# Totals' terms on VectorE in PSUM, two late TensorE fillers, and a new order of one attention step

**Profile.** The page is one execution under the profiler, slowest core; times in us unless marked ns, Lnnn a source line. Parts: engine busy times, 40 slices in busy tenths (PEclk is TensorE's granted clock), DMA queues, the critical chain, the costliest instruction groups (busy, mean ns, idle before and its releaser), DMA issues.

```text
span 341.5 us, 6604 instructions; the slowest of 8 cores (338.1 to 341.5 us)
## 1 busy us (share of the span) xinstructions
PE 328.5 (96%) x2593; PEld 289.5 (85%) x2593; DVE 241.1 (71%) x385; ACT 211.2 (62%) x404; POOL 94.5 (28%) x111
## 2 busy tenths in 40 slices
PE   6997789999989999999999999999999999999996
PEld 6655678899977998899899899989989987788984
DVE  5867969487685589379568837937874867789913
ACT  4996676185893478188449718826864847668410
POOL 1999981022232141043024005102302312000000
PEclk9998999999999999999999999999999999999999
DMA  6990078967347236633723543572474243772203
GB/s 134 254 228 14 3 229 237 310 233 245 107 125 246 97 101 181 240 123 130 267 99 123 197 176 123 182 252 71 171 210 159 101 152 125 208 252 59 98 2 123
DMA packets 16863, 54.51 MB, mean 160 GB/s; under 512 B 2112, under 2 KB 3776, under 8 KB 16832
## 3 DMA queue, kind: packets, MB, share of 16 engines
q1 hardware_dynamic: 16016, 51.46, 47.8%
q0 software_dynamic: 816, 2.62, 2.4%
HBM read 50.93 MB, written 2.10 MB: 155 GB/s over the span
## 4 chain that ended last, share of the span: by engine, by line
PE 87%; ACT 5%; DVE 3%; issue 2%; DMA 1%; DVEq 0%; ACTq 0%
PE acc L1027 11%; PE acc L1025 11%; PE acc L1026 11%; PE proj L1025 10%; PE proj L1027 10%; PE proj L1026 10%; PE score L1150 4%; PE acc L1105 2%; PE acc L1109 2%; PE acc L1106 2%; PE turn L1159 2%; PE pair L808 2%; PE pair L815 1%; PE pair L774 1%; PE turn L1025 1%
## 5 line engine op out<-in xcount | busy, mean ns | idle before, releaser
L1439 DVE TENSOR_TENSOR wl<-raw,wh 128x1024 fp32r<-128x1024 f32 x90 | 108.0, 1220 | 14.6 <-ACT wh L1253 14.2
L1253 ACT ACTIVATE wh<-raw 128x1024 fp32r<-128x1024 f32 x90 | 93.0, 1055 | 22.0 <-PE acc L1027 17.7
L1025 PE MATMUL proj<-xh,wh 128*128 128x256 f32 x336 | 95.7, 285 | 0.0
L1026 PE MATMUL proj<-xl,wh 128*128 128x256 f32 x336 | 93.4, 278 | 0.0
L1027 PE MATMUL proj<-xh,wl 128*128 128x256 f32 x336 | 93.4, 278 | 0.0
L1026 PEld LDWEIGHTS proj<-xl,wh 128*128 128x128 f32 x336 | 63.4, 189 | 0.4
L1025 PEld LDWEIGHTS proj<-xh,wh 128*128 128x128 f32 x336 | 63.2, 188 | 0.4
L1027 PEld LDWEIGHTS proj<-xh,wl 128*128 128x128 f32 x336 | 63.3, 189 | 0.0
L1320 ACT ACTIVATE prob<-prob,stat 128x128 f32<-128x128 f32 x64 | 24.9, 391 | 50.4 <-DVE stat L1543 50.4
L981 POOL TENSOR_TENSOR rot<-rot,sin_by 128x256 f32<-128x256 f32 x40 | 34.9, 873 | 60.3 <-ACT rot L1314 60.1
L1025 PE MATMUL acc<-wh,oh 128*128 128x512 f32 x128 | 50.9, 398 | 0.0
(11 more groups left out here) (224 smaller groups left out, 505.1 us busy)
## 6 DMA issues: line engine op xcount, KB each, us to landing
raw<-in_stream SPq DMA_DIRECT2D x92, 512.0 KB, 4.6
qsc<-qsc SPq DMA_DIRECT2D x4, 256.0 KB, 6.2
h_rows<-hx POOLq DMA_DIRECT2D x8, 128.0 KB, 3.9
h<-h_rows POOLq DMA_DIRECT2D x2, 512.0 KB, 10.5
out<-h SPq DMA_DIRECT2D x3, 256.0 KB, 2.2
bias<-in_bias POOLq DMA_DIRECT2D x1, 512.0 KB, 13.8
out<-h SPq DMA_DIRECT2D x2, 128.0 KB, 1.9
steps<-in_steps SPq DMA_DIRECT2D x1, 192.0 KB, 4.3
```

The costliest lines, as they stand in the source:

```text
L1025: mm(out, wah, bh, start=start, stop=False)
L1026: mm(out, wah, bl, start=False, stop=False)
L1253: nc.scalar.activation(dst, src, ACT.Copy).then_inc(done, 1)
L1439: v.tensor_tensor(dst, src, hi.bitcast(F32), ALU.subtract).then_inc(done, 1)
```

**Old kernel.**

- median of three runs: 343.13 us
- profiled execution: its time: 343.28 us
- profiled execution: span of the slowest core: 341.5 us
- spans of the 8 cores: 338.1 to 341.5 us
- TensorE busy: 328.5 us (96%)
- VectorE busy: 241.1 us (71%)
- ScalarE busy: 211.2 us (62%)
- GpSimd busy: 94.5 us (28%)
- TensorE's share of the chain that ended last: 87%

**Reference program.**

```python
dtA = A * dt[:, None]                              # 128 steps x 64 states, complex
Cc = Bc * (x[..., 0] + 1j * x[..., 1]) * (jnp.exp(dtA) - 1.0) / A
h = 2.0 * einsum('chn,hnl->chl', Cc, exp(dtA[:, :, None] * arange(1024))).real   # [16, 128, 1024]

y = layernorm(h)
q, k, v = rope(y @ wq.T), rope(y @ wk.T), y @ wv.T # 32 query heads, 8 key/value heads of 128
h = h + softmax(mask + q @ k.T / sqrt(128)) @ v @ wo.T

y = layernorm(h)
out = h + y @ W.T + bias + sum_e w_e * (y @ A_e.T) @ Bf_e.T     # rank 16 each
```

**Patch.** Three things. (1) Two GpSimd multiplications and a subtraction on 128x128 elements go; VectorE multiplies the terms into a free part of PSUM, the second with its sign turned, and sums both in one reduction. `totals()` moves ahead of the wait for `w_turned`. (2) TensorE runs two fillers before `result(6)` and two after the last `pick`. (3) In attention step 0, ScalarE and VectorE take `probs_high(0)` / `probs_low(0)` and `attn_high(0)` / `attn_low(0)` earlier, and some splits of weights later; the number of splits stays.

```diff
+LATE_FILL = (2, 2)
...
+    terms_ps = pair_ps[3][:, 0, 0:2 * BPC * N].rearrange("q (i c n) -> q i c n", i=2, c=BPC)
...
             def totals():
-                dve.wait_ge(terms_ready, 1)
-                link(v.reduce_sum(total_ps, terms[:, 2], mybir.AxisListType.X))
+                dve.wait_ge(far_parts, 1)
+                dve.wait_ge(job_read, ROW_JOB + 2)
+                v.tensor_tensor(terms_ps[:, 0], f[:, 0], channels(far_re), ALU.mult)
+                link(v.scalar_tensor_tensor(terms_ps[:, 1], f[:, 1], -1.0, channels(far_im), ALU.mult, ALU.mult))
+                link(v.reduce_sum(total_ps, terms_ps.rearrange("q i c n -> q c i n"), mybir.AxisListType.XY))
                 v.tensor_copy(total_by[:], total_ps.unsqueeze(2).broadcast_to([P, BPC, NA])).then_inc(total_ready, 1)
...
+            totals()
             dve.wait_ge(w_turned, 1)
-            totals()
             left(0, 0)
...
-            link(g.tensor_scalar(far_re, far_re, -1.0, None, ALU.add))
-            g.tensor_tensor(terms[:, 0], f[:, 0], channels(far_re), ALU.mult)
-            link(g.tensor_tensor(terms[:, 1], f[:, 1], channels(far_im), ALU.mult))
-            g.tensor_tensor(terms[:, 2], terms[:, 0], terms[:, 1], ALU.subtract).then_inc(terms_ready, 1)
+            g.tensor_scalar(far_re, far_re, -1.0, None, ALU.add).then_inc(far_parts, 1)
...
             pick(4)
+            pe.wait_ge(left_parts, LEFT_COUNT[-1])
+            fill(LATE_FILL[0], 1)
             result(6)
             result(7)
             pick(5)
             pick(6)
             pick(7)
+            pe.wait_ge(row_dve, len(DVE_ROWS))
+            fill(LATE_FILL[1], 0)
... (ScalarE, step 0)
                     exps(1)
+                    probs_high(0)
                     rotate(nxt + 2)
-                    probs_high(0)
                     split()
-                    split()
+                    attn_high(0)
                     rotate(nxt + 3)
-                    attn_high(0)
-                    split()
                     split()
                     rotate(nxt + 4)
                     probs_high(1)
                     split()
+                    split()
                     attn_high(1)
-                    for _ in range(GQ - 3):
-                        split()
+                    split()
+                    split()
... (VectorE, step 0)
                     inverse(1)
+                    probs_low(0)
                     cosine_part(nxt + 2)
-                    probs_low(0)
-                    split()
                     roped(nxt + 2)
                     split()
+                    attn_low(0)
                     cosine_part(nxt + 3)
-                    attn_low(0)
+                    split()
                     roped(nxt + 3)
-                    split()
-                    split()
                     cosine_part(nxt + 4)
                     probs_low(1)
                     roped(nxt + 4)
                     split()
+                    split()
                     attn_low(1)
-                    for _ in range(GQ - 3):
-                        split()
+                    split()
+                    split()
```

More of the change, by code:

```diff
@@ L165, in s4d @@
     far = sb("far", [P, 8, N])
-    terms = sb("terms", [P, 3, BPC, N])
     groups, total_by = sb("groups", [P, S4, NG]), sb("total_by", [P, BPC, NA])
@@ L212, in s4d @@
     far_ready = sem("far_ready")
-    terms_ready, total_ready = sem("terms_ready"), sem("total_ready")
+    far_parts, total_ready = sem("far_parts"), sem("total_ready")
     means_ready, means_kept = sem("means_ready"), sem("means_kept")
```

**After the run.** The edit cost 0.95% of the run time.

The changed kernel takes 346.5 us, against 343.1 us before: a ratio of 1.0095, 95% interval 1.0072 to 1.0117. It is slower by 3.3 us (343.14 to 346.47), where 0.9 us less was forecast.

A forecast was written before the change was run, and what follows sets the result against it. From about 46 us on TensorE, busy nearly without a break, was taken to set the time. 343.1 - 1.1 (order of step 0) + 0 (totals) + 0.2 (fillers) = 342.2 us, expected between 340.9 and 343.6.

The forecast's parts named there:

- the 2.62 us in which VectorE had only waited: VectorE's wait for the turned weights, into which the totals move; this part of the change was given 0.
- GpSimd's earlier start: GpSimd starts its rows about 1 us earlier; no gain, as the last results do not wait for them.
- The new order of step 0: Attention step 0: high probabilities start 0.80 us earlier, two TensorE waits shrink or go; together -1.1 us.
- the two waits that went: TensorE, step 0: 0.90 us before attend(0), about 0.8 to go; 0.28 us before the probabilities' second turn, all to go.
- the splits moved back: Weight splits moved later in step 0 still come before TensorE needs their chunks, with half a microsecond at the tightest.
- The late fillers: Two before result(6) leave 0.1 to 0.2 us; two after the last pick fit TensorE's 0.52 us wait; together +0.2 us.
- The forecast worst case: Late splits at two chunks of step 0's output projection cost 2.4 us, fillers their full 1.1 us: 345.5 us.

**Why the prediction was wrong.**

**The main cause.** The change costs 3.3 us because VectorE's two new multiplications take 2.5 us each instead of 0.3. They run while GpSimd multiplies 128x1024 elements in 2.37 us a piece, and each ends just after one of those (23.91 and 26.28 us, behind 23.75 and 26.13). The change itself brought the two together: it freed GpSimd, which started these rows at 21.38 us, just when VectorE started on the totals. With GpSimd held back until the totals are done, the same two instructions took 0.30 and 0.29 us and the kernel 340.4 us; with the totals alone put back it took 340.2 us. So the new totals cost 6.3 us (346.5 - 340.2), with the rest of the change in place. With TensorE's standstill filled the kernel took 344.0 us: 2.5 us of the 6.3 are TensorE's clock, and the other 3.8 us mostly the late chain in the front, the means, the left factors and the rows behind them. Not every core pays each time: in the seven timed runs of the changed kernel 7 of 56 cores kept a mean clock of 0.999 or more and took 337.4 to 338.8 us, as little as with the totals put back. No timeline shows such a core, so it is open whether its multiplications were quick.

**The failed step.** The prediction put the totals into the 2.62 us in which VectorE had only waited, and gave that part 0. The idle time was there, but the two multiplications that were to fill it got no price. Just before, operations on 128x128 had taken 0.28 to 0.29 us, when GpSimd was on short operations of its own; these took 2.52 and 2.45 us. The trace before held the warning twice. In the first place, a VectorE and a GpSimd operation that overlap, both with two inputs in SBUF, already cost each other time there, as on core 0 (start, duration in us, engine, operation):

```profile
16.23 0.46 POOL L559 TENSOR_TENSOR f<-f 128x128 f32<-128x128 f32 x1
16.26 1.51 DVE L416 TENSOR_TENSOR qsc<-qsc,qmag 128x1024 f32<-128x1024 f32 x1 [1.28 <-ACT qsc L623]
16.65 1.44 POOL L560 TENSOR_TENSOR f<-f 128x128 f32<-128x128 f32 x1
```

The GpSimd operation that started under the VectorE one took 1.44 us instead of 0.46, and the VectorE one, which started under the GpSimd operation before it, 1.51 us instead of 1.23 (core 3, where the two do not meet). In the second place, while GpSimd works on its rows, VectorE's operations of 1.21 us on 128x1024 always have one input in PSUM, and none of them is slowed; the new ones have `f` and `far` in SBUF, both. The Trainium skill, page "SBUF — State Buffer", section "Who interferes with whom", says that a VectorE instruction with two SBUF inputs contends with a GpSimd instruction that reads SBUF, and that the port pair which the two share is an exclusive lock. The trace agrees: 2.52 and 2.45 us beside GpSimd, 0.30 and 0.29 us without it. That the output lies in PSUM did not help.

**What a late total does.** TensorE stood still for 2.75 us in front of the means, and behind that the granted clock was 0.73 in the window from 28 to 34 us on core 0 (0.73 to 0.78 on cores 1, 6 and 7), with 0.50, the level of 1.2 GHz, in its first 2 us. With the standstill filled by twelve matmuls whose results nobody reads and everything else as slow as before, the clock there was 1.00 on all eight cores of the profiled execution and the kernel took 344.0 us instead of 346.5. The prediction had no term for this, since it saw no late total. The Trainium skill, page "TensorE: Matmul & The Clock Gate", section "HAM oscillation — how this bites in real kernels", describes matmuls that start with the clock halved because TensorE waited before them; this trace agrees, with the 0.50 behind the 2.75 us. The metric sharpens it: it is the slowest of eight cores, and in all seven timed runs of the changed kernel at least one had a mean clock of 0.985 to 0.99.

**GpSimd's earlier start** was foreseen (21.38 us instead of 22.58) and given no gain. It brings none: it runs into a wait of 2.47 us for ScalarE's magnitudes, which the late means delay, and it lays the rows over the new multiplications. What it would be worth beside quick totals was not measured; in the variant where GpSimd starts its rows only behind them (23.05 us on the core read) the kernel is as quick as with the old totals.

**The new order of step 0** was forecast at -1.1 us. The step shrank from 27.9 to 26.9 us, and with this order alone the kernel took 342.1 us against 343.1 (the interval of that ratio, 0.9951 to 1.0004, includes 1). The mechanism was right in the two waits that went: 0.90 and 0.28 us. The claim that the splits moved back still come in time was wrong: one of them is now waited for, 0.49 us. That the size agrees is in part luck, as on core 0 the waits then come to 1.23 - 0.49 = 0.7 us, and the other 0.2 us is a shorter busy time of TensorE (26.42 against 26.66 us) that nothing here explains.

**The late fillers** were forecast to cost 0.2 us and to win nothing, since the clock was already full there. They win 1.9 us (340.2 us with the order and the fillers, 342.1 us with the order alone). The prediction read the clock of one profiled execution, and there it was indeed full behind 46 us on all cores. In the profiled execution with the order alone, cores 1 and 5 fell to the lower clock just as the values began (0.88 mean from 46 to 60 us on core 1, behind a pause of 1.43 us), and one such core sets the time. The kernel before also pays for falls of the clock, here or elsewhere (on core 0 of its profile from 28 to 34 us): in 14 of its 15 timed runs beside the variants at least one core had a mean clock of 0.994 to 0.995, and in the one without such a core it took 340.8 us instead of 343.1.

**The sum again:** 343.1 - 1.0 (order) - 1.9 (fillers) + 6.3 (totals) = 346.5 us. It closes because each price is the difference of two of the measured times, so it is no check of them, and in another order the prices could differ. The forecast worst case, 345.5 us, named late splits and costly fillers; neither was what happened.

**What to carry to other kernels.**

Before work goes to an engine because it is idle there, look at what its neighbour does in the same microseconds: here a VectorE operation with both inputs in SBUF took as long as the GpSimd operation beside it, and this showed as a long busy time and not as a wait. Putting the short operations in front of the long ones cured it (0.30 us). Keeping one input in PSUM may do so too: it was not tried, but VectorE's other operations of that kind were not slowed. Where the metric is the slowest of several cores, read the granted clock of all cores and several runs before calling a filler useless.

**What the runs showed of the hardware.**

- A VectorE multiplication of 128x128 with both inputs in SBUF took 2.52 us beside GpSimd multiplications of 2.37 us, and 0.30 us without them. GpSimd's own rows kept their length (2.37 us with the waiting VectorE, 2.36 without). So it was the short operation that waited, each time for a whole long one, and the profile counted the wait as its busy time. In attention step 0 of the kernel before it is the other way round: GpSimd's rotations that start while VectorE takes a low part of weights (1.22 us, two inputs in SBUF) took 1.51 and 1.73 us instead of 0.74, and VectorE kept its 1.22.
- Behind a standstill of TensorE of 2.55 to 2.75 us at the same place the granted clock from 28 to 34 us was 0.73 to 0.78 on cores 0, 1, 6 and 7 of one execution. The cores do not all lose the same: in the timed runs of this kernel their mean clocks went from 0.985 to 1.0, and their spans from 337.4 to 345.1 us.
- A pause of 1.15 us among short matmuls, at the same place in one execution of the kernel with the new order alone, was followed by the lower clock on core 5 and not on core 4. One of 1.43 us on core 1 was followed by it, one of 0.88 us on core 3 of the kernel before was not.
